# First attention: the additive mask and the residual add go from VectorE to GpSimd

**Profile.** The page is one execution under the profiler, slowest core; times in us unless marked ns, Lnnn a source line. Parts: engine busy times, 40 slices in busy tenths (PEclk is TensorE's granted clock), DMA queues, the critical chain, the costliest instruction groups (busy, mean ns, idle before and its releaser), DMA issues.

```text
span 2791.7 us, 73929 instructions
## 1 busy us (share of the span) xinstructions
PE 2633.5 (94%) x21504; PEld 2420.4 (87%) x21504; DVE 2479.8 (89%) x6384; ACT 1581.3 (57%) x5457; POOL 1247.4 (45%) x1931
## 2 busy tenths in 40 slices
PE   7999999989999999999999999999999989999998
PEld 6888888879999999888888888888888879888887
DVE  6888888897777778999999899899989989999999
ACT  5877877875444445333333477677766763333333
POOL 0000000005555555666666544444434446666665
PEclk9999999999999999999999999999999999999999
DMA  3222222123222113222222311121112112222222
GB/s 121 68 75 65 66 75 68 63 76 102 66 66 64 62 65 112 88 82 94 75 94 80 120 52 57 60 68 59 56 56 69 63 66 74 85 94 75 94 79 68
DMA packets 177939, 210.98 MB, mean 76 GB/s; under 512 B 13776, under 2 KB 177872, under 8 KB 177872
## 3 DMA queue, kind: packets, MB, share of 16 engines
q1 hardware_dynamic: 177872, 210.16, 23.6%
HBM read 147.20 MB, written 62.91 MB: 75 GB/s over the span
## 4 chain that ended last, share of the span: by engine, by line
PE 49%; DVE 21%; issue 16%; ACT 12%; DVEq 1%; POOL 0%; DMA 0%; ACTq 0%; SPq 0%; POOLq 0%
PE bank L547 21%; ACT prob L659 8%; PE bank L377 4%; PE bank L434 4%; PE bank L575 4%; PE bank L393 4%; DVE score L869 3%; PE bank L529 3%; DVE neg_max L877 2%; PE bank L468 2%; PE bank L342 2%; PE bank L565 2%; DVE prob L1058 1%; PE bank L566 1%; PE bank L452 1%
## 5 line engine op out<-in xcount | busy, mean ns | idle before, releaser
L659 ACT ACTIVATE prob<-score,neg_max 128x128 f32<-128x128 f32 x1536 | 597.2, 395 | 221.1 <-DVE neg_max L877 217.6
L547 PE MATMUL bank<-w_hi,xT_hi 128*128 128x384 f32 x1728 | 601.6, 348 | 0.7 <-issue 0.7
L547 PE MATMUL bank<-w_lo,xT_hi 128*128 128x384 f32 x1728 | 584.9, 339 | 0.0
L547 PE MATMUL bank<-w_hi,xT_lo 128*128 128x384 f32 x1728 | 584.7, 338 | 0.0
L1236 POOL TENSOR_TENSOR y_var<-y_mv,ln_eps 128x1 f32<-128x1 f32 x256 | 55.3, 216 | 825.3 <-DVE y_mv L813 818.1
L377 PE MATMUL bank<-xT_hi,w_hi 128*128 128x256 f32 x1152 | 334.6, 290 | 53.9 <-DVE xT_lo L830 39.1
L1333 POOL TENSOR_TENSOR side_lo<-score,side_hi 128x384 fp32r<-128x384 f32 x192 | 201.8, 1051 | 305.5 <-ACT side_hi L750 305.5
L547 PEld LDWEIGHTS bank<-w_hi,xT_hi 128*128 128x128 f32 x1728 | 324.4, 188 | 0.9 <-issue 0.9
L547 PEld LDWEIGHTS bank<-w_lo,xT_hi 128*128 128x128 f32 x1728 | 324.9, 188 | 0.0
L377 PE MATMUL bank<-xT_lo,w_hi 128*128 128x256 f32 x1152 | 324.5, 282 | 0.0
L377 PE MATMUL bank<-xT_hi,w_lo 128*128 128x256 f32 x1152 | 324.4, 282 | 0.0
(11 more groups left out here) (109 smaller groups left out, 6614.3 us busy)
## 6 DMA issues: line engine op xcount, KB each, us to landing
between<-y_out SPq DMA_DIRECT2D x256, 192.0 KB, 1.9
x_in<-between SPq DMA_DIRECT2D x128, 384.0 KB, 3.9
x_res<-between SPq DMA_DIRECT2D x96, 384.0 KB, 3.4
adj_in<-in_adj SPq DMA_DIRECT2D x160, 128.0 KB, 3.4
x_in<-in_x SPq DMA_DIRECT2D x32, 384.0 KB, 4.0
x_res<-in_x SPq DMA_DIRECT2D x32, 384.0 KB, 3.4
out_dram<-y_out SPq DMA_DIRECT2D x64, 192.0 KB, 1.9
w_raw<-in_L_gnn_Wq SPq DMA_DIRECT2D x2, 576.0 KB, 6.2
```

The source lines that it names most:

```text
L547: last = nc.tensor.matmul(dst, xT[a][:, c, g * N:(g + 1) * N], w[b][:, weight, c, :], start=x == 0, stop=x == len(steps) - 1)
L659: last = nc.scalar.activation(prob[g][:, r, m, :], score[g][:, r, m, :], ACT.Exp, bias=neg_max[g][:, hd:hd + 1], accum_out=p_sum[g][:, hd: ...
```

**Starting point.**

| what | value |
|---|---|
| median time | 2793.15 us |
| the profiled execution's span | 2791.7 us |
| PE (TensorE) busy | 2633.5 us, 94% |
| DVE (VectorE) busy | 2479.8 us, 89% |
| ACT (ScalarE) busy | 1581.3 us, 57% |
| POOL (GpSimd) busy | 1247.4 us, 45% |
| chain that ended last | PE 49%, DVE 21%, issue 16%, ACT 12%, POOL 0% |
| granted TensorE clock | 9 tenths or more in each of 40 slices |

**Computes.**

```python
scores = einsum('bhqd,bhkd->bhqk', q, k) / sqrt(32)
scores = scores + beta * adj
scores = where(adj > 0, scores, -9e15)
probs  = softmax(scores)
att    = einsum('bhqk,bhkd->bqhd', probs, v)          # 64 x 128 x 384
x      = layernorm(x + att)
```

**Patch.** In the first attention GpSimd makes the mask in three operations instead of VectorE in two, and adds the residual to the weighted copy in SBUF, in place. VectorE keeps the weighted copy and the statistics; its order is otherwise unchanged. TensorE, ahead of writing a graph's output bank again, waits for the weighted copy instead of the residual add.

```diff
 # TensorE, weigh_values
-                    hold(pe, res_used, R0 + g - 1)
+                    hold(pe, weighted_ready if ph["masked"] else res_used, R0 + g - 1)
 # VectorE
-                def opening_mask(j, J, s):
-                    dve.wait_ge(adj_loaded[s], slot_count(j + PAIRS * p, s))
-                    nc.vector.tensor_scalar(s_mask[:, :, :], adj_in[s][:, :, :], 0.0, MASKED,
-                                            ALU.is_le, ALU.mult).then_inc(mask_ready, 1)
-                    dve.wait_ge(mask_ready, J + 1)
-                    nc.vector.scalar_tensor_tensor(s_add[s][:, :, :], adj_in[s][:, :, :], beta_col[:, 0:1],
-                                                   s_mask[:, :, :], ALU.mult, ALU.add).then_inc(s_add_ready, 1)
...
                 def residual(i, I, s, g):
                     n, R0 = 2 * I + g, i + PAIRS * ph["r"]
                     dve.wait_ge(mixed_in_psum, n + 1)
-                    dve.wait_ge(res_loaded[s], slot_count(R0, s))
                     sums = PAIR_BANKS[g][:, 0:D]
                     if ph["masked"]:
+                        hold(dve, result_ready, 2 * (i - 1) + g + 1)
                         dve.wait_ge(rcp_ready, 2 * (n + 1))
                         nc.vector.tensor_tensor(y[g] <- sums * p_rcp[g]).then_inc(weighted_ready, 1)
-                        dve.wait_ge(weighted_ready, n + 1)
-                        sums = y[g][:, :]
-                    else:
-                        dve.wait_ge(bo_added, i + 1)
+                        return
+                    dve.wait_ge(res_loaded[s], slot_count(R0, s))
+                    dve.wait_ge(bo_added, i + 1)
                     nc.vector.tensor_tensor(y[g][:, :], sums, x_res[s][:, g, :], ALU.add).then_inc(res_used, 1)
...
-                    if main and opening and ph["masked"]:
-                        opening_mask(i + 1, J, o)
                     if main:
                         split_weights(p + 1, split_here(i))
                         residual(i, I, s, 0)
 # GpSimd, opening
+                    if ph["masked"]:
+                        hold(pool, s_add_ready, J)
+                        nc.gpsimd.tensor_tensor(s_add[s][:, :, :], adj_in[s][:, :, :],
+                                                beta_col[:, :].unsqueeze(2).to_broadcast([128, 2, N]), ALU.mult)
+                        nc.gpsimd.tensor_scalar(s_mask[:, :, :], adj_in[s][:, :, :], 0.0, MASKED,
+                                                ALU.is_le, ALU.mult).then_inc(mask_ready, 1)
+                        pool.wait_ge(mask_ready, J + 1)
+                        nc.gpsimd.tensor_tensor(s_add[s][:, :, :], s_add[s][:, :, :], s_mask[:, :, :],
+                                                ALU.add).then_inc(s_add_ready, 1)
+                        return
...
+                def add_residual(i, I, s, g):
+                    pool.wait_ge(res_loaded[s], slot_count(i + PAIRS * ph["r"], s))
+                    pool.wait_ge(weighted_ready, 2 * I + g + 1)
+                    nc.gpsimd.tensor_tensor(y[g][:, :], y[g][:, :], x_res[s][:, g, :], ALU.add).then_inc(res_used, 1)
 # GpSimd, step
-                    if not is_last(i) and not ph["masked"]:
+                    if main and ph["masked"] and not is_first(i):
+                        add_residual(i - 1, I - 1, o, 1)
+                    if not is_last(i):
                         opening(i + 1, J, o)
...
                         if not is_first(i):
                             make_rstd(ph, i - 1, 1)
+                        if ph["masked"]:
+                            add_residual(i, I, s, 0)
                         make_rstd(ph, i, 0)
```

More of the change, by code:

```diff
@@ L954, in step @@
                     I, J, o = i + PAIRS * k, i + 1 + PAIRS * k, 1 - s
-                    opening, closing, start = not is_last(i), main and not is_first(i), not main
+                    opening, closing = not is_last(i), main and not is_first(i)
                     if closing:
@@ L962, in step @@
                         close_convolution(PHASES[p - 1])
-                    if start and ph["masked"]:
-                        opening_mask(0, J, o)
                     if main:
@@ L1289, in attention @@
                 run_pairs(pool, step)
+                if ph["masked"]:
+                    add_residual(PAIRS - 1, PAIRS * (k + 1) - 1, 1, 1)
             def row_factor(ph, i, s, g):
@@ L1366, in _ @@
             pool.wait_ge(consts_set, len(fills))
+            pool.wait_ge(cols_loaded, 16 * 3)
             for tile, op, fill, sign in ((ident[:, :], ALU.not_equal, 1.0, 1), (triangles[:, 0, :], ALU.is_gt, 0.0, 1),
```

**After the run.** Change in run time: +0.48%.

After the change the kernel takes 2806.76 us (median of 4 runs, 2804.95 to 2808.92) against 2793.39 us before (median of 4 runs): ratio 1.0048, 95% interval 1.0034 to 1.0062, so 13.4 us slower. The profiled execution's span is 2807.2 us.

What follows compares the result with a forecast made beforehand. The prediction took each step's chain through ScalarE, TensorE, then VectorE's program as the bound; VectorE waiting for GpSimd's first-graph add adds 31 x 0.32 = 10 us to 2793 us, giving 2803 us, range 2795 to 2809.

Steps and rivals of the forecast that it cites:

- Its mechanism: First attention: VectorE's row statistics, next in its order, must wait for GpSimd's first-graph residual add; chance of slower 0.68.
- Its sum of 10 us: First attention: 31 steps, each longer by the lower end of the forecast growth, 0.32 us, make 10 us.
- The size: Weighted copy to row statistics: 0.56 us copy, 1.12 us GpSimd add, two handoffs of 0.05 to 0.1 us; 1.78 to 1.88 us.
- the lower end: The 0.32 us of the forecast growth of 0.32 to 0.42 us for each step of the first attention.
- The mask: VectorE's two mask operations precede the weighted copy, which already idled 0.44 us for TensorE; removing them gives idling, no gain.
- The second graph's add and the earlier release of the output bank: Add falls mid-step while TensorE is the chain, its 0.48 us off the path; nothing on the chain awaits the release.
- GpSimd's mask has time to spare: GpSimd's mask in each step: three operations of about 0.62 us, with several microseconds to spare.
- The feared way to the other side: Second graph's exponentials set the step; moving its add saves 0.48 us, the 0.32 us is hidden: 2778 us; faster 0.10.

**Why the prediction was right: the first graph's add lay on the chain.**

The prediction was 2803 us, slower, in a range of 2795 to 2809 us; the time is 2806.8 us. Its mechanism holds. Its sum of 10 us lacks a term for the start, and the range covers that by its width and not by a reason.

- The main cause is that VectorE, which works through its list in order, waits for GpSimd's residual add of the first graph of each pair before it goes on to the next pair's transposed input and scores. It waits 0.89 us in each step of the trace, and a step is 0.35 us longer than before: 9.7 of the 14.4 us that the first attention lost in the traces. With that add alone moved to GpSimd, and no mask, the kernel took 2809.3 us against 2791.8 us before, 17.5 us more, where the whole change cost 13.4 us; with that add alone put back on VectorE, and the mask and the second graph's add left on GpSimd, it took 2798.2 us, 6.4 us more than before. With all adds on GpSimd and the row statistics put behind the next pair's two splits of the input, so that VectorE has work for that time, it took 2776.8 us, 15.0 us less than before. The Trainium skill, PSUM — Partial Sum Buffer, section "Engine vs sequencer instructions", says that VectorE's and GpSimd's queues are "strict FIFO"; the 0.89 us of idling with ready work behind it agrees.
- The size: it forecast 1.78 to 1.88 us from the weighted copy to the statistics, against 1.46 us before, from another GpSimd operation of 1.12 us and two handoffs of 0.05 to 0.1 us. Measured: 0.57 us of copy, 0.07 us to GpSimd, 1.17 us of add, 0.02 us back, 1.83 us; the add was a little longer and the second handoff shorter than said, and the two cancel. It forecast 0.32 to 0.42 us a step and, from the lower end, 10 us for 31 steps; the traces have 9.7 us, with 0.35 us a step in the middle and less in the first and last steps. That the lower end was the right one to take had no reason in it. The Trainium skill, GPSIMD Engine Reference, section 4.1, puts an elementwise operation of two inputs on GpSimd at about twice VectorE's time; the trace has 1.01 to 1.17 us against 0.56 us, and agrees.
- The mask: it said that VectorE's two mask operations stood just ahead of a wait for TensorE, so that taking them away gives idling and no gain. The idle time there went from 0.44 to 1.11 us. The kernel with only the add moved had steps 0.07 us longer than the whole change. So the mask, the second graph's add and the release of the bank together, not taken apart, give back that little, all of it in every second step, where VectorE's list has the jump of a loop of two steps (19.69 against 19.54 us).
- The second graph's add and the earlier release of the output bank: it said that nothing on the chain waits for them. With the first add back on VectorE and both of these kept, a step took 19.04 us against 18.99 us before: no gain, as said. (In that run 0.07 us of a step are a wait that stands between copy and add, so a gain of a few hundredths of a microsecond could be hidden.)
- GpSimd's mask has time to spare: it said 3 x 0.62 us. It is 0.62, 1.07 and 0.74 us, 2.4 us, and ends ten microseconds ahead of its reader.
- What the sum left out: the start. GpSimd now waits for the bias and beta columns before it makes the identity matrix, and TensorE's first transposes went from 4.13 to 15.36 us. Most of that is hidden, since before the change the chain ran through the weights and TensorE's first products began only at 14.93 us (18.27 us after it); moving the wait behind the identity gave 2.5 us (2798.2 to 2795.7 us). The first weighted copy of the changed kernel is 3.8 us later than before, the most of the three traces with that wait (2.6 to 3.8 us). And from the last weighted copy of a first graph to the next phase it takes 1.0 us more: 0.6 us with the first graph's add back on VectorE, 0.4 us with that add alone moved, so both adds have a part in it. Start and end, 4.8 us of the 14.4 us in the traces, stand nowhere in the prediction.
- The feared way to the other side, that the second graph's exponentials set the step, is not what the trace shows: from the first key product to the mixed output, with TensorE alone on the chain, it was 10.52 us before and after.

Open: with the first add back on VectorE and the wait at the start moved, 3.9 us (interval 1.7 to 7.0 us) over the kernel before remain in the times. The first attention ends within 0.2 us of before in the traces, but the profiled execution was the fastest of its ten and no slower than the profiled one before, so the traces can't say where the 3.9 us lie.

**What to carry to other kernels.**

An operation that goes to a less busy engine should be looked at from its reader: if the reader is the engine that gave it away, and stands next in its list, the engine saves its own operation and waits for the other's; here it saved 0.5 us and the other took 1.2 us. Move the reader too, behind work that is ready; here that one move turned a loss of 13 us into a gain of 15 us. And a wait added to an engine's preamble holds back all that the preamble makes behind it, here the identity matrix and TensorE's first transposes, so it belongs right before its first use.

**What the runs showed of the hardware.**

GpSimd's add of 128x384 took 1.01 us for the second graph, beside VectorE's scores and maxima, and 1.16 us for the first graph, beside VectorE's normalise from SBUF to SBUF; between 100 and 600 us the first kind took 1.002 to 1.021 us with the first graph's adds on VectorE, and the second kind 1.159 to 1.167 us where it was moved alone. The normalise kept its 0.47 us. In the first step no normalise runs beside the first graph's add, and there the add took 0.999 to 1.005 us in the three traces that have it on GpSimd. The Trainium skill, SBUF — State Buffer, section "Who interferes with whom", says that VectorE's `tensor_scalar` from SBUF can take the port pair that it shares with GpSimd, and that the other then "fully blocks". The trace agrees in which operation is slowed. The slowing is 0.15 us, where the two ran side by side for 0.30 us (320.99 to 321.29 us), so a block over the whole of that time isn't shown.

GpSimd's `tensor_scalar` of 128x256 with two operations (compare, then multiply) took 1.07 us, longer than its `tensor_tensor` of the same size (0.62 and 0.74 us); on VectorE the same operation took 0.29 us.
